# The last additions of a routed expert layer in another order, with ten constant matmuls at the end of the expert loop

## The chip, the cores and the metric

One Trainium2 chip, one core of it. The metric is the device time of one execution in microseconds (us), as a median over runs.

## The reference

2048 tokens of 256 numbers (32 sequences of 64). First a cross attention whose scores are over the feature axis, added to x; then a layer norm, a router that picks 8 of 64 experts for each token, and the experts with a capacity of 128 tokens each, added again:

```python
x = x + _L0_xattn_ref(_layernorm(x, axis=-1), ctx_2048, ctx_2048)
x = x + _L0_ffn_ref(_layernorm(x, axis=-1), router_weight, gate_proj, up_proj, down_proj)
...
h = jax.nn.silu(jnp.einsum('ecd,edi->eci', xe, gate_proj)) * jnp.einsum('ecd,edi->eci', xe, up_proj)
ye = jnp.einsum('eci,eid->ecd', h, down_proj)
contrib = jnp.where(valid[:, None], ye[se, posc], 0.0) * flat_w[order][:, None]
out = jnp.zeros((m, d), x.dtype).at[tok].add(contrib)
```

## The kernel before

The tokens lie in 16 tiles of 128 rows. A first part (to about 85 us) does attention, norm and routing for each tile and leaves three things: `x1`, the attention's result, in SBUF; a table of the normed rows in HBM (DRAM of the chip); and an index of which rows each expert takes. The change touches nothing there.

The expert loop (`step_e` of TensorE, VectorE and ScalarE, run over steps 0 to 67 by `run`) gathers an expert's rows with GpSimd, and pipelines one expert over four steps: the transpose at step e (L984), gate and up at e + 1 (L992), the second transpose at e + 2 (L1001), the down projection at e + 3 (L1014). An expert's result goes back to its tokens in one of three ways:

- Experts 14 to 61 are scattered with addition into two tables in HBM in turn, `sum0` and `sum1` (GpSimd, L448). The second to last scatter ends `sum0` (`FIRST_DONE`), the last `sum1` (`LAST_DONE`).
- Experts 0 to 13 are split into three bf16 parts (`ye_parts`) and added to the tiles by matmuls with 0/1 matrices (`token_hot`, L1024), 42 for each tile, spread over the loop; VectorE adds each tile (L636) and brings `x1` to the scale of the unnormalized shares at once (the factor `e_sum`).
- Experts 62 and 63 are the late group. Their parts come at the end of the loop, through a chain of ScalarE and VectorE steps (L804, L809, L655, L664), and `parts_ready` is raised for each. Then TensorE runs 6 matmuls for each of the 16 tiles (L1037), 96 in all, of which the first 3 need expert 62 alone and all others need both. Their results fill PSUM, one tile in each half bank, and `late_ready` counts the tiles.

Then the last additions. They are written for groups of 4 tiles (`WIDE`), g = 0 to 3, on VectorE, in an order written out by hand at the end of its program:

- `late_add(g)` (L694) adds the PSUM results of the group to `x1`. It waits for `late_ready` of its four tiles.
- `first_add(g)` (L703) adds the group's part of `sum0`, which SP loads back into SBUF.
- `last_add(g)` adds the part of `sum1`. For g = 0 and 1 it is one wide addition (L713), and ScalarE then multiplies each tile by `p_toprec` (`scale_last`, L821). For g = 2 and 3 ScalarE scales `x1` first (`scale_early`, L821 too), and `last_add` is four scalar_tensor_tensor (L718), one for each tile.

SP loads `sum0` once its last scatter has landed, in 8 transfers of two tiles (256 KB each, L337), and `sum1` behind it in 8 more. I number these 16 loads 0 to 15. So `first_add(g)` needs loads 2g and 2g + 1, and `last_add(g)` needs loads 8 + 2g and 9 + 2g. Then SP issues 8 stores of the output, 0 to 7, of two tiles each and in this order (L344): stores 0 to 3 wait for `last_scaled`, stores 4 to 7 for `last_added`. SP takes its instructions strictly one after the other, so a store whose data are ready still stands behind an earlier one that waits. The order on VectorE before:

```python
late_add(0); late_add(1); first_add(0); first_add(1); late_add(2); first_add(2)
last_add(0); late_add(3); first_add(3); last_add(1); last_add(2); last_add(3)
```

(Each is a line of its own in the file; so are ScalarE's `scale_early(2)`, `scale_last(0)`, `scale_early(3)`, `scale_last(1)`.)

TensorE's clock is granted by the chip at one of two levels, 1.2 or 2.4 GHz. The kernel already has matmuls on a constant tile of ones, with 384 columns each, in its first part and before the expert loop (L918, L958, L964); nobody reads what they write.

Of the kernel before, what the change touches and what calls it, by code (L numbers as in the profile page):

```python
# [7 lines left out]
P = 128  # L8
# [5 lines left out]
EXPERTS, INNER, TOPK = 64, 96, 8  # L14
# [26 lines left out]
SPIN_COLS = 384  # L41
# [2 lines left out]
SPIN_SCORES = ((4, 4), (3, 2))  # L44
SPIN_RANK = (6, 1)
SPIN_INDEX = (0, 1, 0, 34)
EPS = 1e-5
KEY = TOKENS
MARK = -3.0e38
# [12 lines left out]
def build(nc, tok, wgu, wd, wr, out):  # L62
# [6 lines left out]
    with ExitStack() as ctx:  # L69
        def sb(name, shape, dt=F32):  # L70
            return ctx.enter_context(nc.sbuf_tensor(name, shape, dt))

        def sem(name):
            return ctx.enter_context(nc.semaphore(name))
# [28 lines left out]
        ones = sb("ones", [P, P], F16)  # L103
# [56 lines left out]
        ps = ctx.enter_context(nc.psum_tensor("ps", [P, 8, 512], F32))  # L160
# [16 lines left out]
        def xeT_ps(e2):  # L177
            return ps[:, e2, 0:D]
# [20 lines left out]
        def late_wide(g):  # L199
            return ps[:, g * WIDE // 2:(g + 1) * WIDE // 2, :].rearrange("p b (c d) -> p (b c) d", d=D)  # L200

        def comb_ps(t2):
            return ps[:, 6 + t2, 0:D]

        def token_in(t2):
# [43 lines left out]
        late_in_ready, late_hot_ready, late_ready, late_added = map(sem, (  # L249
            "late_in_ready", "late_hot_ready", "late_ready", "late_added"))  # L250
        LAST = 8
        last_loaded = [tok_loaded[n * LAST:(n + 1) * LAST] for n in range(SUMS)]
        last_half = sem("last_half")
# [94 lines left out]
        def _(pool):  # L348
            def rstd(t, a, mv_ready, mv, ve_ready, ve, rstd_ready, out_, shift_ready, shift, times):

                pool.wait_ge(mv_ready, t + 1)
                pool.tensor_scalar(ve[:, a:a + 1], mv[:, a, 1:2], EPS, times, ALU.add, ALU.mult).then_inc(ve_ready, 1)  # L352
                pool.wait_ge(ve_ready, t + 1)
# [114 lines left out]
        def _(dve):  # L468
# [221 lines left out]
            def late_add(g):  # L690

                t = g * WIDE
                dve.wait_ge(late_ready, t + WIDE)
                dve.tensor_tensor(x1[:, t:t + WIDE, :], late_wide(g), x1[:, t:t + WIDE, :], ALU.add  # L694
                                  ).then_inc(late_added, 1)

            def first_add(g):

                t, n = g * WIDE, FIRST_DONE
                for c in range(t // w, (t + WIDE) // w):  # L700
                    dve.wait_ge(last_loaded[n][c], 2 * 16)
                dve.wait_ge(late_added, g + 1)
                dve.tensor_tensor(x1[:, t:t + WIDE, :], last[n][:, t:t + WIDE, :], x1[:, t:t + WIDE, :], ALU.add  # L703
                                  ).then_inc(last_half, 1)

            def last_add(g):

                t, n = g * WIDE, LAST_DONE
                for c in range(t // w, (t + WIDE) // w):
                    dve.wait_ge(last_loaded[n][c], 2 * 16)  # L710
                dve.wait_ge(last_half, g + 1)
                if g < POST:
                    dve.tensor_tensor(x1[:, t:t + WIDE, :], last[n][:, t:t + WIDE, :], x1[:, t:t + WIDE, :], ALU.add  # L713
                                      ).then_inc(last_summed, 1)
                else:
                    for u in range(t, t + WIDE):
                        dve.wait_ge(early_scaled, u - POST * WIDE + 1)
                        dve.scalar_tensor_tensor(x1[:, u, :], last[n][:, u, :], p_toprec[:, u:u + 1], x1[:, u, :],  # L718
                                                 ALU.mult, ALU.add).then_inc(last_added, 1)

            late_add(0)
            late_add(1)
            first_add(0)
            first_add(1)
            late_add(2)
            first_add(2)
            last_add(0)
            late_add(3)
            first_add(3)
            last_add(1)  # L730
            last_add(2)
            last_add(3)

# [1 line left out]
        def _(act):  # L735
# [82 lines left out]
            def scale(g, ready):  # L818

                for t in range(g * WIDE, (g + 1) * WIDE):  # L820
                    act.activation(x1[:, t, :], x1[:, t, :], ACT.Copy, scale=p_toprec[:, t:t + 1]).then_inc(ready, 1)  # L821

            def scale_early(g):

                act.wait_ge(last_half, g + 1)
                scale(g, early_scaled)

            def scale_last(g):

                act.wait_ge(last_summed, g + 1)  # L830
                scale(g, last_scaled)

            scale_early(2)
            scale_last(0)
            scale_early(3)
            scale_last(1)

        @block.tensor
        def _(pe):
# [81 lines left out]
            def step(s, ok):  # L921
# [29 lines left out]
                if s >= TILES - 2:  # L951
                    spin_late(SPIN_INDEX[s - TILES + 2])

# [7 lines left out]
            def spin_late(times):  # L961

                for _ in range(times):
                    pe.matmul(ps[:, 0, 0:SPIN_COLS], ones[:, :], ones[:, :].unsqueeze(1).broadcast_to([P, SPIN_COLS // P, P]),  # L964
                              start=True, stop=True)
# [3 lines left out]
                      start=True, stop=False)  # L969
# [5 lines left out]
            def step_e(s, ok):  # L975
                if ok(1) and s - 1 >= EARLY and (s - 1) % LATE == 0:
                    pe.wait_ge(late_loaded[(s - 1 - EARLY) // LATE], 32)
                if ok(0):

                    e, a, r = s, s % 2, s % XRING  # L980
                    pe.wait_ge(gathered[r], 16 * (e // XRING + 1))
                    reused(pe, xeT_copied, e, 2)
                    for c in range(DC):
                        mm = pe.transpose(xeT_ps(a)[:, c * P:(c + 1) * P], xe[:, r, c * P:(c + 1) * P], ident[:, :])  # L984
                    mm.then_inc(xeT_ready, 1)
                if ok(1):

                    e, a = s - 1, (s - 1) % 2
                    pe.wait_ge(xeT_copied, e + 1)
                    reused(pe, h_ready, e, 2)  # L990
                    for c in range(DC):
                        mm = pe.matmul(gu_ps(a), xeT[:, a, c * P:(c + 1) * P],  # L992
                                       wgu_sb[:, e % SLOTS, c * 2 * INNER:(c + 1) * 2 * INNER],
                                       start=(c == 0), stop=(c == DC - 1))
                    mm.then_inc(gu_ready, 1)
                if ok(2):

                    e, a = s - 2, (s - 2) % 2
                    pe.wait_ge(h_ready, e + 1)
                    reused(pe, hT_copied, e, 1)  # L1000
                    pe.transpose(hT_ps, h[:, a, :], ident[:, :]).then_inc(hT_ready, 1)  # L1001
                if ok(3):

                    e, a = s - 3, (s - 3) % 2
                    pe.wait_ge(hT_copied, e + 1)
                    if e <= HOT:
                        reused(pe, rest_ready, e, 2)
                    elif e <= COLD_END:
                        pe.wait_ge(ye_copied, e - HOT)
                        if e == COLD_END:  # L1010
                            pe.wait_ge(comb_added, TILES)
                    elif e >= COLD_END + 2:
                        pe.wait_ge(rest_ready, part_of(e) - 1)
                    pe.matmul(ye_ps(e), hT[:, a, :], wd_sb[:, e % SLOTS, :], start=True, stop=True  # L1014
                              ).then_inc(ye_ready, 1)
                for g in range(max(s - COMB, 0) * PER_STEP, min(max(s - COMB + 1, 0) * PER_STEP, TILES * HOT * PARTS)):

                    t, k = g // (HOT * PARTS), g % (HOT * PARTS)
                    if g == 0:
                        pe.wait_ge(parts_ready, HOT)  # L1020
                    if k == 0:
                        pe.wait_ge(token_hot_ready, t + 1)
                        reused(pe, comb_added, t, 2)
                    mm = pe.matmul(comb_ps(t % 2), token_hot[:, t % 2, k // PARTS, :], ye_parts[:, k // PARTS, k % PARTS, :],  # L1024
                                   start=(k == 0), stop=(k == HOT * PARTS - 1))
                    if k == HOT * PARTS - 1:
                        mm.then_inc(comb_ready, 1)

            run(step_e)

            for t in range(TILES):

                pe.wait_ge(late_hot_ready, t + 1)
                for k in range(LATE_HOT * PARTS):
                    if t == 0 and k % PARTS == 0:
                        pe.wait_ge(parts_ready, HOT + k // PARTS + 1)
                    mm = pe.matmul(late_ps(t), late_hot[t][:, k // PARTS, :], ye_parts[:, HOT + k // PARTS, k % PARTS, :],  # L1037
                                   start=(k == 0), stop=(k == LATE_HOT * PARTS - 1))
                mm.then_inc(late_ready, 1)
# [41 lines left out]
```

## Time and profile before

| what | us |
|---|---|
| median of 3 runs | 290.84 |
| lowest and highest run | 289.88, 292.75 |
| the profiled execution | 291.03 |
| its span, from its first to its last instruction | 289.3 |
| TensorE busy in the span | 267.6 |
| VectorE busy | 182.8 |

The span starts with the first instruction, and all times of the trace count from there. PE is a matmul, PEld the load of its stationary operand, DVE VectorE, ACT ScalarE, POOL GpSimd, SPq the queue from which SP issues transfers. In rows of the timeline the first number is the start, the second the length; merged rows give a count behind x. The program's tiles `tok_sb` and `wgu_sb` hold `x1` and, at the end, the loaded sums.

### The profile page before, as it was taken

The page shows a single profiled execution, that of the slowest core. Times are in us where ns is not written, and L with a number is a line of the kernel's source. Part 1 is how long each engine was busy: PE and PEld are TensorE (multiplying, and loading weights), DVE is VectorE, ACT ScalarE, POOL GpSimd, SP SyncE. Part 2 cuts the span into 40 slices and gives each one's busy share as a digit, 9 for nine tenths or more (in the row PEclk, how much of TensorE's full clock was granted, in tenths as well). Part 3 has the DMA queues.
Part 4 walks back from the last instruction along what each step waited for, and adds up shares of the span by engine and source line. Part 5 has one row for each costly group of instructions (what it writes and reads, how often), then busy time and mean ns, then how long its engine had stood idle before and what let it go on. Part 6 is the DMA issues. An engine that isn't in the chain of part 4 may idle for free.

```text
span 289.3 us, 6287 instructions
## 1 busy us (share of the span) xinstructions
PE 267.6 (93%) x1955; PEld 210.2 (73%) x1955; DVE 182.8 (63%) x550; ACT 144.4 (50%) x435; POOL 194.2 (67%) x259
## 2 busy tenths in 40 slices
PE   8999999999999899899999999999999999996910
PEld 3555665656666789788888888888888888884800
DVE  3789999999973489925554635454544444232793
ACT  2679898898840788433333332332333323331062
POOL 7576766766435777778777887878887888772000
PEclk9999999999999999999999999999999999998975
DMA  7999978976442598867668866778667545556976
GB/s 245 370 357 344 290 265 257 364 243 187 150 131 60 132 293 249 265 165 162 123 147 180 175 148 113 180 165 169 130 137 179 105 84 90 94 72 113 326 258 219
DMA packets 31776, 55.95 MB, mean 193 GB/s; under 512 B 3776, under 2 KB 18368, under 8 KB 31744
## 3 DMA queue, kind: packets, MB, share of 16 engines
q1 hardware_dynamic: 21952, 38.77, 41.4%
q0 software_dynamic: 9792, 16.78, 30.9%
q8 instruction: 16, 0.26, 0.4%
q14 instruction: 16, 0.13, 0.1%
HBM read 39.91 MB, written 15.63 MB: 192 GB/s over the span
## 4 chain that ended last, share of the span: by engine, by line
PE 68%; DVE 17%; issue 6%; ACT 5%; POOL 1%; DMA 1%; DVEq 0%; ACTq 0%; POOLq 0%
PE ps L1024 25%; PE ps L992 14%; PE ps L1014 9%; PE ps L984 5%; DVE sbias L483 4%; ACT probs L752 3%; PE ps L1001 3%; PE ps L903 2%; PE ps L964 2%; PE ps L1037 2%; DVE slot_hot L580 2%; PE ps L861 2%; DVE tok_sb L541 1%; DVE stats L545 1%; PE ps L848 1%
## 5 line engine op out<-in xcount | busy, mean ns | idle before, releaser
L448 POOL DMA_INDIRECT sum<-probs,index x46 | 72.4, 1574 | 16.7 <-issue 12.2
L1024 PE MATMUL ps<-tok_sb,token_hot 128*128 128x256 bf16 x672 | 80.7, 272 | 0.0
L433 POOL DMA_INDIRECT xe<-table,index x64 | 63.6, 994 | 23.2 <-issue 15.5
L1024 PEld LDWEIGHTS ps<-tok_sb,token_hot 128*128 128x128 bf16 x672 | 65.4, 97 | 13.4
L795 ACT ACTIVATE xeT<-ps 128x256 f32<-128x256 f32 x64 | 24.3, 382 | 71.1 <-PE ps L984 71.0
L642 DVE COPY hT<-ps 96x128 f32<-96x128 f32 x64 | 18.4, 287 | 62.3 <-PE ps L1001 62.0
L992 PE MATMUL ps<-wgu_sb,xeT 128*128 128x192 f32 x256 | 52.3, 327 | 0.3 <-ACT xeT L795 0.3
L992 PEld LDWEIGHTS ps<-wgu_sb,xeT 128*128 128x128 f32 x256 | 40.2, 190 | 0.5 <-ACT xeT L795 0.5
L1014 PE MATMUL ps<-wd_sb,hT 96*128 96x256 f32 x128 | 38.2, 381 | 0.1
L752 ACT ACTIVATE probs<-ps,sbias 128x256 f32<-128x256 f32 x64 | 29.4, 470 | 6.1 <-DVE sbias L483 6.0
L672 DVE TENSOR_TENSOR token_hot<-within,ps 128x1792 bf16<-128x1792 f16 x16 | 32.1, 2006 | 0.0
L814 ACT ACTIVATE probs<-ps 128x256 f32<-128x256 f32 x48 | 18.4, 383 | 15.2 <-PE ps L1014 14.0
L984 PE MATMUL ps<-ident,xe 128*128 128x128 f32 x128 | 24.3, 273 | 0.0
L800 ACT ACTIVATE sg<-ps 128x96 f32<-128x96 f32 x64 | 16.0, 250 | 15.9 <-PE ps L992 15.9
L648 DVE SCALAR_TENSOR_TENSOR h<-ps,xe,sg 128x96 f32<-128x96 f32 x64 | 19.5, 304 | 5.9 <-ACT sg L800 5.8
L848 PE MATMUL ps<-xn,tok_sb 64*128 64x256 f32 x128 | 21.9, 425 | 0.4 <-ACT xn L741 0.4
L1014 PEld LDWEIGHTS ps<-wd_sb,hT 96*128 96x128 f32 x128 | 19.4, 191 | 2.5 <-issue 0.2
L483 DVE TENSOR_REDUCE sbias<-ps 128x4 f32<-128x1024 f32 x16 | 19.5, 1216 | 2.1 <-PE ps L848 1.6
L352 POOL TENSOR_SCALAR ve<-mv 128x1 f32<-128x1 f32 x32 | 6.2, 194 | 20.1 <-DVE mv L555 17.1
L354 POOL TENSOR_TENSOR rstd<-ve,neg_half 128x1 f32<-128x1 f32 x32 | 17.6, 549 | 2.7
L1001 PE MATMUL ps<-ident,h 128*96 128x128 f32 x64 | 17.6, 275 | 1.7 <-DVE h L648 1.6
L984 PEld LDWEIGHTS ps<-ident,xe 128*128 128x128 f32 x128 | 16.4, 141 | 2.5 <-DMA xe<-table,index 0.4
(117 smaller groups left out, 404.8 us busy)
## 6 DMA issues: line engine op xcount, KB each, us to landing
wgu_sb<-in_wgu SPq DMA_DIRECT2D x32, 384.0 KB, 4.0
tok_sb<-in_tok SPq DMA_DIRECT2D x16, 384.0 KB, 5.7
wd_sb<-in_wd SPq DMA_DIRECT2D x32, 192.0 KB, 4.6
sum<-zeros SPq DMA_DIRECT2D x2, 2176.0 KB, 11.3
wgu_sb<-sum SPq DMA_DIRECT2D x16, 256.0 KB, 6.7
table<-row SPq DMA_DIRECT2D x16, 160.0 KB, 2.8
out_x<-tok_sb SPq DMA_DIRECT2D x8, 256.0 KB, 2.4
xe<-table,index POOLq DMA_INDIRECT x64, 3.5
```

Of the source, the lines that this page charges most:

```text
L433: pool.indirect_dma_start(xe[:, r, :], None, table, bass.IndirectOffsetOnAxis(ap=index[:, e:e + 1], axis=0)).then_inc(gathered[r], 16)
L448: pool.indirect_dma_start(sums[n], rows, ye[:, k % YRING, :], None, compute_op=ALU.add).then_inc(scattered[n], 16)
L483: dve.reduce_max(sbias[:, a, :], scores_ps(a).rearrange("p b (c d) -> p (b c) d", c=DC), axis=AX.X, negate=True).then_inc(sbias_ready, 1)
L672: dve.tensor_tensor(token_hot[:, t % 2, :, :], within[:, :].unsqueeze(1).broadcast_to([P, HOT, P]), token_in(t % 2)[:, t, :].unsqueeze(2). ...
L752: act.activation(probs[:, a, n * D:(n + 1) * D], scores_ps(a)[:, n // DC, (n % DC) * D:(n % DC + 1) * D], ACT.Exp, bias=sbias[:, a, n:n + ...
L795: act.activation(xeT[:, a, :], xeT_ps(a), ACT.Copy).then_inc(xeT_copied, 1)
L848: mm = pe.matmul(scores_ps(a)[:, b, c * D:(c + 1) * D], tok_sb[rows, t, D + c * P:D + (c + 1) * P], xn[rows, a, :], start=True, stop=True)
L984: mm = pe.transpose(xeT_ps(a)[:, c * P:(c + 1) * P], xe[:, r, c * P:(c + 1) * P], ident[:, :])
L992: mm = pe.matmul(gu_ps(a), xeT[:, a, c * P:(c + 1) * P], wgu_sb[:, e % SLOTS, c * 2 * INNER:(c + 1) * 2 * INNER], start=(c == 0), stop=(c ...
L1001: pe.transpose(hT_ps, h[:, a, :], ident[:, :]).then_inc(hT_ready, 1)
L1014: pe.matmul(ye_ps(e), hT[:, a, :], wd_sb[:, e % SLOTS, :], start=True, stop=True).then_inc(ye_ready, 1)
L1024: mm = pe.matmul(comb_ps(t % 2), token_hot[:, t % 2, k // PARTS, :], ye_parts[:, k // PARTS, k % PARTS, :], start=(k == 0), stop=(k == HOT ...
```

## The change

It reorders the last additions on VectorE, moves the waits with them (a group's `late_add` now follows its `first_add`, save for group 0, so ScalarE's early scaling waits for `late_added`), swaps two calls on ScalarE, and adds ten matmuls on ones: six behind step 66 of the expert loop (`SPIN_END`), which is behind the down projection of expert 63, and four behind the first three late matmuls (`SPIN_LATE`).

```diff
+SPIN_END = (0, 0, 6, 0)
+SPIN_LATE = 4
...
                 dve.wait_ge(late_ready, t + WIDE)
+                if g >= 1:
+                    dve.wait_ge(last_half, g + 1)
                 dve.tensor_tensor(x1[:, t:t + WIDE, :], late_wide(g), x1[:, t:t + WIDE, :], ALU.add
...
                     dve.wait_ge(last_loaded[n][c], 2 * 16)
-                dve.wait_ge(late_added, g + 1)
+                if g == 0:
+                    dve.wait_ge(late_added, 1)
...
                 dve.wait_ge(last_half, g + 1)
+                dve.wait_ge(late_added, g + 1)
...
             late_add(0)
-            late_add(1)
             first_add(0)
             first_add(1)
+            late_add(1)
+            first_add(2)
             late_add(2)
-            first_add(2)
             last_add(0)
+            last_add(1)
+            first_add(3)
             late_add(3)
-            first_add(3)
-            last_add(1)
             last_add(2)
             last_add(3)
...
             def scale_early(g):
-                act.wait_ge(last_half, g + 1)
+                act.wait_ge(late_added, g + 1)
...
             scale_early(2)
             scale_last(0)
+            scale_last(1)
             scale_early(3)
-            scale_last(1)
...
+                if s >= EXPERTS:
+                    spin_end(SPIN_END[s - EXPERTS])
+
+            def spin_end(times):
+                for _ in range(times):
+                    pe.matmul(ps[:, 4, P:P + SPIN_COLS], ones[:, :], ones[:, :].unsqueeze(1).broadcast_to([P, SPIN_COLS // P, P]),
+                              start=True, stop=True)
...
                     if t == 0 and k % PARTS == 0:
+                        if k > 0:
+                            spin_end(SPIN_LATE)
                         pe.wait_ge(parts_ready, HOT + k // PARTS + 1)
```

## Rows read from the trace of the kernel before

**Rows 1.** Chain that ended last, in order of time: start, us, what.

```profile
263.92 6.77 PE ps L1037 x45
```

**Rows 2.** Timeline from 262 us to the end: TensorE, VectorE and ScalarE.

```profile
262.60 0.49 PE L1037 MATMUL ps<-tok_sb,slot_hot 128*128 128x256 bf16 x3 [1.47 <-DVE tok_sb L655]
263.92 4.79 PE L1037 MATMUL ps<-tok_sb,slot_hot 128*128 128x256 bf16 x27 [0.83 <-DVE tok_sb L655]
267.73 1.23 DVE L694 TENSOR_TENSOR tok_sb<-ps,tok_sb 128x1024 f32<-128x1024 f32 x1 [3.87 <-PE ps L1037]
...
270.71 1.22 DVE L694 TENSOR_TENSOR tok_sb<-ps,tok_sb 128x1024 f32<-128x1024 f32 x1 [1.75 <-PE ps L1037]
271.85 2.35 DVE L703 TENSOR_TENSOR tok_sb<-wgu_sb,tok_sb 128x1024 f32<-128x1024 f32 x2
...
272.47 1.47 PE L1037 MATMUL ps<-tok_sb,expert_tok 128*128 128x256 bf16 x12
...
273.78 1.47 PE L1037 MATMUL ps<-tok_sb,vT 128*128 128x256 bf16 x12
274.12 1.22 DVE L694 TENSOR_TENSOR tok_sb<-ps,tok_sb 128x1024 f32<-128x1024 f32 x1
...
275.47 1.22 DVE L703 TENSOR_TENSOR tok_sb<-wgu_sb,tok_sb 128x1024 f32<-128x1024 f32 x1
276.61 1.22 DVE L713 TENSOR_TENSOR tok_sb<-wgu_sb,tok_sb 128x1024 f32<-128x1024 f32 x1
276.73 3.30 ACT L821 ACTIVATE tok_sb<-tok_sb,p_toprec 128x256 f32<-128x256 f32 x8 [13.32 <-DVE tok_sb L703]
...
280.35 3.30 ACT L821 ACTIVATE tok_sb<-tok_sb,p_toprec 128x256 f32<-128x256 f32 x8 [0.33 <-DVE tok_sb L703]
281.37 3.25 DVE L718 SCALAR_TENSOR_TENSOR tok_sb<-wgu_sb,p_toprec,tok_sb 128x256 f32<-128x256 f32 x8
```

**Rows 3.** The loads of the sums (L337): issue durations min/median/max; first and last start; landing.

```profile
L337 SPq DMA_DIRECT2D wgu_sb<-sum x16: 326/442/1518, 263.1 to 272.3; - x16
...
DMA to landing us min/median/max: 3.1/6.7/7.2
```

**Rows 4.** Timeline of SP's queue: loads 1, 3 and 9 as they are issued.

```profile
263.43 1.52 SPq L337 DMA_DIRECT2D wgu_sb<-sum  x1
...
265.47 0.43 SPq L337 DMA_DIRECT2D wgu_sb<-sum  x1
...
268.90 0.52 SPq L337 DMA_DIRECT2D wgu_sb<-sum  x1
```

**Rows 5.** DMA view of the same loads 1, 3 and 9: us from issue to landing.

```profile
wgu_sb<-sum SPq DMA_DIRECT2D x1, 256.0 KB, 6.9
...
wgu_sb<-sum SPq DMA_DIRECT2D x1, 256.0 KB, 6.1
...
wgu_sb<-sum SPq DMA_DIRECT2D x1, 256.0 KB, 6.6
```

**Rows 6.** The stores of the output (L344), as rows 3.

```profile
L344 SPq DMA_DIRECT2D out_x<-tok_sb x8: 372/441/693, 279.3 to 285.7; - x8
...
DMA to landing us min/median/max: 2.2/2.4/3.2
```

**Rows 7.** Timeline of SP's queue: store 3 as it is issued.

```profile
283.68 0.37 SPq L344 DMA_DIRECT2D out_x<-tok_sb  x1
```

**Rows 8.** Windows of 2 us: engines' busy us, PEclk, DMA share, GB/s.

```profile
262.00:264.00 2.00, 0.57 (x4) 0.31 (x5) 1.28 (x3) 0.65 (x2) 1.51 (x1) 1.00 0.28 46
264.00:266.00 2.00, 2.00 (x15) 1.55 (x16) 0.00 (x0) 0.00 (x0) 0.00 (x0) 0.72 0.89 182
266.00:268.00 2.00, 2.00 (x11) 1.40 (x10) 0.27 (x1) 0.00 (x0) 0.00 (x0) 0.50 0.71 173
```

**Rows 9.** Timeline of TensorE: constant matmuls, and the down projections of experts 62 and 63.

```profile
76.66 0.82 PE L958 MATMUL ps<-ones 128*128 128x384 f16 x4
...
260.02 1.10 PE L1014 MATMUL ps<-wd_sb,hT 96*128 96x256 f32 x4
```

## The prediction

> **What bounds the kernel now.** I read the chain that ended last, in order of time, then the timeline of its last 27 us, then SP's queue and the landings of its transfers, and last the windows with the granted clock. In the chain the expert loop is TensorE's, and the change leaves it alone. From 263.92 the chain lies on the late matmuls, 45 of them, 6.77 us [rows 1], and from 270.71 to the end on VectorE's last additions and the stores. The reader is to see four things there.
>
> First, VectorE. Its first late addition runs at 267.73, after an idle time of 3.87 that a matmul ended; the second starts at 270.71, again after a wait for TensorE; from then on VectorE has no wait for TensorE any more [rows 2]. A wide addition starts 1.13 to 1.14 behind the one before it (270.71 to 271.85, 275.47 to 276.61). Where it waits for the very addition ahead of it, the distance is 1.35 (274.12 to 275.47: `first_add(2)` waits for `late_add(2)`). Call the two 1.13 and 1.35. The eight narrow operations take 3.25 and end at 284.62 [rows 2].
>
> Second, the stores. The last is issued at 285.7, though its data were ready at 284.62, and takes 3.2 to land where the quickest takes 2.2 [rows 6]. Store 3 left at 283.68 [rows 7], held by ScalarE, whose second run of eight scalings is 280.35 to 283.65 [rows 2]. Stores 4 to 7 follow it as fast as SP issues, one in (285.7 - 283.7) / 4 = 0.5 us, and pile up. So about 1.1 us in SP's queue and 1.0 in landing are lost behind VectorE. The span ends at 289.3, 0.4 after the last landing (285.7 + 3.2 = 288.9).
>
> Third, the loads of the sums. The 16 are issued between 263.1 and 272.3 [rows 3]. Load 1 is issued at 263.43 and lands 6.9 later, at 270.3; load 3 at 265.47 + 6.1 = 271.6; load 9 at 268.90 + 6.6 = 275.5 [rows 4, 5]; load 15 at 272.3 + 7.2 = 279.5 [rows 3]. From load 1 on they land (275.5 - 270.3) / 8 = 0.65 apart. In the order of before none is late: `first_add(0)` runs at 271.85.
>
> Fourth, the clock. It is granted in full in 262 to 264, where TensorE works 0.57 of 2 us, and falls to half (1.2 GHz) during 264 to 266 [rows 8].
>
> **The change part by part.** *The ten matmuls.* Four with 384 columns take 0.82 at 2.4 GHz, of which one alone is about 0.33, so one adds 0.16 [rows 9]. The six stand behind the down projections (issued from 260.02, done by 261.1 [rows 9]) and ahead of the first late matmul at 262.60 [rows 2]: 6 x 0.16 = 1.0, and at half clock twice that, 2.0, against a gap of about 2.1 from the last issue. The four fall between the first three late matmuls (262.60, 3 x 0.11) and 263.92, when both parts are there: 0.65 in a gap of 1.0; at half clock 1.3, which costs 0.3. So on TensorE's path they cost 0 to 0.3, and I take 0, since the clock is still full there [rows 8]. If that cover is gone, 0.3 on the first late addition, which has slack below.
>
> What they can give: 12 late matmuls take 1.31 at full clock (272.47 to 273.78 [rows 2]), 0.109 each. From 263.92 the fourth tile would be done after 21 of them, at 263.92 + 20 x 0.109 + 0.27 = 266.4 in place of 267.73; group 1 at 269.0 (now 270.7), group 2 at 271.6, group 3 at 274.2. I take it that the clock holds.
>
> Beside this stands the Trainium skill, TensorE: Matmul & The Clock Gate, "What's actually happening": a clock gate halves the engine's clock when it has been idle, and activity releases it. By that rule the late matmuls are all at full clock, and by the row of before alone half of them might still not be; the trace agrees so far as the fall after the idle stretch goes. The sum below comes out the same by either, because neither ends a wait there.
>
> *The new order.* VectorE now does late 0, first 0, first 1, late 1, first 2, late 2, last 0, last 1, first 3, late 3, last 2, last 3. Behind late 0 the engine stands at `first_add(0)`, which needs load 1: 270.3. Everything else on VectorE is queued behind it. I keep the landings of before, since SP's program up to the stores is the same. Then, with 1.35 where an addition waits for the one ahead of it (late 1, late 2 and late 3 each wait for the first addition of their group; before, this was so twice, now three times):
>
> first 0 at 270.37; first 1 at 271.6 (load 3, 0.1 later than VectorE could); late 1 at 272.96; first 2 at 274.09; late 2 at 275.44; last 0 at 276.57 (load 9 came at 275.5); last 1 at 277.70 (load 11, at 275.5 + 2 x 0.65 = 276.8); first 3 at 278.83; late 3 at 280.18; last 2 at 281.31; the end 3.25 later, 284.56.
>
> That is 284.62 before: VectorE gains 0.06. It starts the block of first additions 1.5 earlier, but has `late_add(1)` still ahead of it (1.13) and one dependent pair more (0.22), and 0.1 of waiting for load 3. The late matmuls aren't late anywhere: 269.0 or 270.7 against 272.96, 271.6 or 273.3 against 275.44. So the ten matmuls hide nothing that decides.
>
> *ScalarE and the stores.* Here the order pays. ScalarE needs about 0.40 a tile (8 in 3.30 with the last's 0.49 [rows 2]), and starts 1.26 behind the start of the addition that it waits for (275.47 to 276.73). Early scaling of group 2 from 275.44 + 1.26 = 276.7 to 278.3; group 0 to 279.9; group 1 (summed at 277.70 + 1.26 = 279.0) to 281.5; early scaling of group 3 from 281.5 to 283.1, in time for the last four narrow operations, which begin at 282.9 and need one tile of it at a time. Stores 0 to 3 then go at 279.2, 280.0, 280.8 and 281.6, the last in place of 283.68. Stores 4 to 7 each go as two tiles are done: 282.2, 283.0, 283.8, 284.65. They are 0.8 apart, more than the 0.65 that such a block takes in the loads, so each lands in about 2.2: the last at 286.9, and the span ends 0.4 later at 287.3. That is 2.0 less than 289.3: 1.05 from SP's queue, 0.95 from landing. For this gain the bounds are 0 (a pile up remains, whatever its cause) and 2.1 (last issue at 284.6, landing 2.2); I take 2.0.
>
> **The sum.** The profiled execution took 291.03, the median of the runs is 290.84. 291.03 - 2.0 = 289.0 on its own terms, and 290.84 - 2.0 = 288.8 against the median. Predicted: 288.8, 0.7% less. A measurement of this kernel tells about 1% from no change, which is 2.9 us.
>
> The cost that the trace can't fix is when load 1 lands in the new kernel. Load 0 took 3.1, which is the minimum, and load 1 took 6.9. With 3.1 for load 1 as well it lands at 266.5, and by the spacing of 0.65 load 3 at 267.8, load 9 at 271.7, load 15 at 275.6. From the other side, a load took 7.2 at most: 270.6. I take 270.3 as in the row, since issue and bytes are the same.
>
> **The rivals.**
>
> *The loads land early.* Then VectorE is bound by the late matmuls and by itself: late 0 at 266.4, first 0 at 267.75, first 1 at 268.9, late 1 at 270.2, first 2 at 271.4, late 2 at 272.7, last 0 at 273.8, last 1 at 275.0, first 3 at 276.1, late 3 at 277.45, last 2 at 278.6, end 281.8: 2.7 more, 291.03 - 4.7 = 286.3. For it: the wide spread between loads 0 and 1, so something held part of load 1 that may be elsewhere next time. Against it: a DMA share of 0.89 and 0.71 in these windows [rows 8] at only 180 GB/s says the transfers were slow, not waiting. Something between, load 1 at 269, is likelier: 287.5. In this case alone the clock counts: at half clock late 0 stays at 267.73 and the end is 1.3 later, 287.6.
>
> *The clock falls nevertheless.* With the loads of before this changes nothing, 288.8 to 289.0. It would show that the ten matmuls do not do what they are for, and no more.
>
> *No gain.* The chain on VectorE is a little longer than worked out (three dependent pairs, two waits more in front of each late addition), or stores collide. A longer chain of 1 to 2 us eats it: 290 to 291.
>
> *Slower.* `first_add(0)` now stands at the head of VectorE's queue with late 1 to 3 behind it. The order of before could bear load 1 until 271.85; the new one can't bear a moment, and the end moves with it one for one. The point from which it is slower is load 1 at 270.3 + 2.0 = 272.3. What could do it: TensorE reads SBUF at double speed in 264 to 268 while the loads write there, or another split among the transfers. Landing with load 6 (0.65 x 5 later, 273.6) costs 3.3: 291.03 - 2.0 + 3.3 = 292.3. Against it: the longest load took 7.2.
>
> **How the numbers follow.** Forecast 0.50; the clock falls, same time, 0.08; loads earlier 0.22; no gain 0.12; slower 0.08. The range goes from 286.7, which leaves out only the end of the early loads, to 290.4, which leaves out the slower case and half of no gain. Faster by over 1% (below 287.9) is most of the early loads and a fringe of the forecast, 0.30. Slower by over 1% (above 293.7) is the far part of the slower case, 0.03. Within 1% is the rest, 0.67.
>
> **What would show it.** Right: `first_add(0)` starts within 0.1 of the landing of load 1, VectorE idle before it for 2 to 3 us; VectorE ends near 284.6; stores 0 to 3 are all out before 282, and the last store is issued within 0.1 of VectorE's end and lands in 2.2 to 2.4; clock 1.00 from 264 to 268. Wrong: `first_add(0)` follows late 0 at once, or VectorE ends more than 1 us from 284.6, or stores 4 to 7 still follow each other at 0.5, or a difference that arises ahead of 260 us.

## The result and the profile after

| | us |
|---|---|
| before, median of 14 runs | 291.16 |
| changed kernel, median of 14 runs | 288.58 (287.71 to 290.42) |
| ratio | 0.9916, 95% interval 0.9896 to 0.9936 |
| profiled execution, its own time and span | 288.42, 286.7 |

Predicted were 288.8 and 0.7% less; measured are 288.58 and 0.84% less, with an interval of 0.64 to 1.04%. The timeline of the changed kernel from 255 us to the end (L698 is `late_add`, L708 `first_add`, L719 and L724 `last_add`, L827 ScalarE's scaling, L1040 the constant matmuls, L1053 the late ones) answers [rows 2]:

```profile
261.46 1.14 PE L1040 MATMUL ps<-ones 128*128 128x384 f16 x6
...
263.42 0.81 PE L1040 MATMUL ps<-ones 128*128 128x384 f16 x4
...
264.42 3.12 PE L1053 MATMUL ps<-tok_sb,slot_hot 128*128 128x256 bf16 x27 [0.19 <-DVE tok_sb L657]
266.92 1.22 DVE L698 TENSOR_TENSOR tok_sb<-ps,tok_sb 128x1024 f32<-128x1024 f32 x1 [2.56 <-PE ps L1053]
...
268.53 1.23 DVE L708 TENSOR_TENSOR tok_sb<-wgu_sb,tok_sb 128x1024 f32<-128x1024 f32 x1 [0.38 <-DMA wgu_sb<-sum]
270.83 1.23 DVE L708 TENSOR_TENSOR tok_sb<-wgu_sb,tok_sb 128x1024 f32<-128x1024 f32 x1 [1.08 <-DMA wgu_sb<-sum]
...
272.16 1.23 DVE L698 TENSOR_TENSOR tok_sb<-ps,tok_sb 128x1024 f32<-128x1024 f32 x1
...
275.88 6.49 ACT L827 ACTIVATE tok_sb<-tok_sb,p_toprec 128x256 f32<-128x256 f32 x16 [11.97 <-DVE tok_sb L698]
278.03 1.22 DVE L708 TENSOR_TENSOR tok_sb<-wgu_sb,tok_sb 128x1024 f32<-128x1024 f32 x1
278.41 5.73 SPq L346 DMA_DIRECT2D out_x<-tok_sb  x8
279.35 1.23 DVE L698 TENSOR_TENSOR tok_sb<-ps,tok_sb 128x1024 f32<-128x1024 f32 x1
280.49 3.25 DVE L724 SCALAR_TENSOR_TENSOR tok_sb<-wgu_sb,p_toprec,tok_sb 128x256 f32<-128x256 f32 x8
```

The reader is to see three things. VectorE now waits for DMA ahead of both first additions, where before it waited for TensorE alone. ScalarE's sixteen scalings are one run of 6.49 without a gap; before they were two of 3.30 with a gap between them. And the eight stores are one run of 5.73. The last was issued at 283.8, as VectorE ended (280.49 + 3.25 = 283.74), and landed in about 2.5, between the 2.2 and 2.9 of this view of the stores, which answers [rows 6]:

```profile
L346 SPq DMA_DIRECT2D out_x<-tok_sb x8: 372/373/428, 278.4 to 283.8; - x8
...
DMA to landing us min/median/max: 2.2/2.7/2.9
```

The windows of the changed kernel, which answer [rows 8], have the clock in full from 262 to 268. The last line, with the DMA engines at a share of 1.00, is that of the stores:

```profile
262.00:264.00 2.00, 1.50 (x11) 0.76 (x9) 0.99 (x4) 1.04 (x3) 1.12 (x1) 1.00 0.58 66
264.00:266.00 2.00, 1.81 (x17) 1.42 (x16) 0.36 (x1) 0.00 (x0) 0.43 (x1) 1.00 0.38 69
266.00:268.00 2.00, 2.00 (x21) 1.80 (x19) 1.08 (x1) 0.00 (x0) 0.00 (x0) 1.00 1.11 302
...
280.00:282.00 2.00, 0.00 (x0) 0.00 (x0) 2.00 (x5) 2.00 (x6) 0.00 (x0) 0.50 1.00 326
```

The late matmuls come in two batches: 3 that need expert 62 alone, and the others from the moment at which both parts are there. Where the 2.6 between the two spans (289.3 and 286.7) lie: the second batch started 0.5 later (263.92 and 264.42). This lies ahead of the change, since the last down projections already started 0.5 later (260.02 and 260.52), and the first constant matmul only at 261.46. From there VectorE's end is 1.38 nearer (284.62 - 263.92 = 20.70, and 283.74 - 264.42 = 19.32), the last store's issue follows at once (1.1 less), and it lands 0.7 sooner (3.2 and 2.5). -0.5 + 1.38 + 1.07 + 0.7 = 2.65. These are two executions of many; what of it belongs to the kernel is for the experiments to say.

### The profile page after: what moved, and what is told of

It reads as the page before. It is cut to its first block, busy times and chain, and to the rows that moved or that the text cites. A ratio compares the mean times of both kernels' runs of the same rounds, so it can differ in the third digit from the quotient of the medians.

```text
span 286.7 us, 6312 instructions
## 1 busy us (share of the span) xinstructions
PE 267.1 (93%) x1965; PEld 210.0 (73%) x1965; DVE 183.0 (64%) x550; ACT 144.6 (50%) x435; POOL 194.5 (68%) x259
## 4 chain that ended last, share of the span: by engine, by line
PE 56%; DVE 16%; DMA 8%; issue 8%; POOL 5%; ACT 4%; SPq 2%; DVEq 0%; ACTq 0%; POOLq 0%
PE ps L1030 24%; PE ps L998 12%; PE ps L1020 8%; DVE sbias L485 5%; PE ps L990 4%; POOL xe L435 3%; ACT probs L758 3%; DMA sum<-probs,index 3%; DVE slot_hot L582 2%; DMA wgu_sb<-sum 2%; PE ps L1007 2%; PE ps L909 2%; SPq L339 2%; DMA xe<-table,index 2%; DVE tok_sb L543 1%
## 5 line engine op out<-in xcount | busy, mean ns | idle before, releaser
L356 POOL TENSOR_TENSOR rstd<-ve,neg_half 128x1 f32<-128x1 f32 x32 | 18.2, 567 | 2.7
```

## The experiments

Twelve kernels in three batches, each batch on one chip beside runs of the kernel before. Ratios are to the kernel before of the same batch; between batches it is the ratios that should be compared, since the kernel before itself differs by up to 0.7 us. The order of VectorE is written in short: L for `late_add`, F for `first_add`, A for `last_add`, with the group's number. Before: L0 L1 F0 F1 L2 F2 A0 L3 F3 A1 A2 A3. Changed: L0 F0 F1 L1 F2 L2 A0 A1 F3 L3 A2 A3.

| kernel | median us | ratio (95%) |
|---|---|---|
| before in batch 1 | 291.20 | |
| e1_no_ones | 288.82 | 0.9927 (0.9895 to 0.9960) |
| e2_ones_only | 290.23 | 0.9967 (0.9942 to 0.9992) |
| e3_group1_early | 289.42 | 0.9935 (0.9908 to 0.9962) |
| e4_turns_only | 290.47 | 0.9974 (0.9949 to 0.9999) |
| before in batch 2 | 291.62 | |
| d1_old_late_loads | 292.59 | 1.0029 (1.0001 to 1.0058) |
| d2_new_late_loads | 291.32 | 0.9998 (0.9970 to 1.0025) |
| v1_late1_in_gap | 289.02 | 0.9914 (0.9880 to 0.9948) |
| v2_gpsimd_first3 | 289.13 | 0.9923 (0.9894 to 0.9953) |
| before in batch 3 | 290.93 | |
| a2_changed_again | 289.07 | 0.9935 (0.9905 to 0.9965) |
| v3_group0_early | 288.03 | 0.9900 (0.9871 to 0.9929) |
| v4_group0_early_no_gpsimd | 288.51 | 0.9909 (0.9878 to 0.9940) |
| v5_all_early | 288.37 | 0.9918 (0.9886 to 0.9950) |

### The parts one by one

**e1, without the ten matmuls.**

```diff
-SPIN_END = (0, 0, 6, 0)
-SPIN_LATE = 4
+SPIN_END = (0, 0, 0, 0)
+SPIN_LATE = 0
```

> The changed kernel without its ten constant matmuls (the new order alone). Theory A (the gain is the early finish of group 1 on ScalarE and with it the stores' queue; TensorE is nowhere late): the clock falls to half for some 3 us, the first late addition comes 1.3 us later, about when load 1 lands, and load 3 still decides the second: within 0.5 us of the changed kernel, 2.1 to 2.6 us below before. Rival B (the clock carries the gain): 1.3 us or more slower than the changed kernel.

Measured 0.9927, 2.1 us below before and within 0.3 us of the changed kernel's median. Rival B, that the clock carries the gain, falls. The windows of e1 show that the clock did fall in its profiled execution:

```profile
264.00:266.00 2.00, 1.16 (x7) 0.64 (x6) 0.67 (x2) 0.39 (x1) 1.55 (x1) 0.78 0.47 67
266.00:268.00 2.00, 2.00 (x12) 1.39 (x10) 0.00 (x0) 0.00 (x0) 0.00 (x0) 0.50 0.77 110
```

Its timeline shows that this wasn't what the end waited for. L0 came late, 4.13 behind the start of the second batch (265.18) and not 2.50, and F0 followed it. But then F1 still waited for load 3, which landed at 273.18:

```profile
269.31 1.23 DVE L698 TENSOR_TENSOR tok_sb<-ps,tok_sb 128x1024 f32<-128x1024 f32 x1 [4.19 <-PE ps L1053]
...
270.67 1.23 DVE L708 TENSOR_TENSOR tok_sb<-wgu_sb,tok_sb 128x1024 f32<-128x1024 f32 x1
273.27 1.23 DVE L708 TENSOR_TENSOR tok_sb<-wgu_sb,tok_sb 128x1024 f32<-128x1024 f32 x1 [1.38 <-DMA wgu_sb<-sum]
```

This execution took 290.88, 2.1 more than e1's median. Of the 2.5 by which its span is longer than the changed kernel's, 0.8 lies ahead of the second batch, and 1.7 came with load 3, 8.0 behind the start of the batch and not 6.3.

**e2, the ten matmuls alone**, in the kernel before.

```diff
+SPIN_END = (0, 0, 6, 0)
+SPIN_LATE = 4
...
+                if s >= EXPERTS:
+                    spin_end(SPIN_END[s - EXPERTS])
...
+                        if k > 0:
+                            spin_end(SPIN_LATE)
```

> The kernel before with the ten constant matmuls and nothing else. Theory A: the clock stays at full level, the late matmuls end 2 us earlier, VectorE starts its first additions when load 1 and 3 land, but stores 4 to 7 still pile up behind store 3: 0 to 1 us below before. Rival B: 1.3 to 2.6 us below before.

Measured 0.9967: 1.0 us, at the edge of Theory A's 0 to 1. The stores' view of e2 has the pile up as before, the last store at 285.3 though VectorE ended at 284.23 (280.98 + 3.25), and the longest landing 3.2:

```profile
L346 SPq DMA_DIRECT2D out_x<-tok_sb x8: 372/440/702, 278.5 to 285.3; - x8
...
DMA to landing us min/median/max: 2.2/2.4/3.2
```

**e3, group 1 finished early and nothing else.**

```diff
             last_add(0)
+            last_add(1)
             late_add(3)
             first_add(3)
-            last_add(1)
...
             scale_last(0)
+            scale_last(1)
             scale_early(3)
-            scale_last(1)
```

> The kernel before with last_add(1) moved directly behind last_add(0) and scale_last(1) ahead of scale_early(3); late and table groups in their old order, no constant matmuls. Theory A: VectorE ends when it did (same 12 additions, two dependent pairs), store 3 leaves 2 us earlier, the last store within 0.1 us of VectorE's end: 2.0 us below before. Rival C (what pays is that the table groups take turns with the late groups): 0 to 0.5 us below before.

Measured 0.9935, 1.8 us. Two calls moved, one on VectorE and one on ScalarE, bring most of the gain (1.1 to 2.7 by the interval). In its stores' view the last goes at 283.7, with VectorE's end at 283.67 (280.42 + 3.25), and no landing is over 2.9:

```profile
L344 SPq DMA_DIRECT2D out_x<-tok_sb x8: 372/372/389, 278.3 to 283.7; - x8
...
DMA to landing us min/median/max: 2.2/2.5/2.9
```

**e4, the complement**: the changed kernel with group 1 put back.

```diff
             last_add(0)
-            last_add(1)
             first_add(3)
             late_add(3)
+            last_add(1)
...
             scale_last(0)
-            scale_last(1)
             scale_early(3)
+            scale_last(1)
```

> The changed kernel with last_add(1) and scale_last(1) put back to their old places behind first_add(3)/late_add(3) and scale_early(3); constant matmuls kept, groups still in turn. Theory A: stores 4 to 7 pile up again at 0.5 us each and the last lands in 3 us: 0 to 0.9 us below before. Rival C: 2 us or more below before.

Measured 0.9974, 0.7 us, and as the timeline of e4 shows, the pile up is back. ScalarE has two runs again, and the stores stretch over 7.12:

```profile
276.01 3.30 ACT L827 ACTIVATE tok_sb<-tok_sb,p_toprec 128x256 f32<-128x256 f32 x8 [12.44 <-DVE tok_sb L698]
...
278.54 7.12 SPq L346 DMA_DIRECT2D out_x<-tok_sb  x8
...
279.61 3.30 ACT L827 ACTIVATE tok_sb<-tok_sb,p_toprec 128x256 f32<-128x256 f32 x8 [0.30 <-DVE tok_sb L698]
280.62 3.25 DVE L724 SCALAR_TENSOR_TENSOR tok_sb<-wgu_sb,p_toprec,tok_sb 128x256 f32<-128x256 f32 x8
```

The four together: with the matmuls in both, turns make no difference that can be told (e2 290.23, e4 290.47); without them in either, neither (e3 289.42, e1 288.82, intervals that overlap). Group 1 early is worth 1.8 alone and, on top of the rest, 1.4 to 1.9 by the medians (e4 against the changed kernel: 290.47 and 288.58 or 289.07) or 1.1 to 1.7 by the ratios. The matmuls are worth 1.0 in the old order; in the new one -0.2 to 0.3 by the ratios (e1 against the changed kernel's 0.9935 and 0.9916), which is not told from nothing.

One thing the four leave open is the clock in the runs without a profile. For each run the mean granted clock over its span is known, and the time of the kernel before goes with it. Of its 72 runs in the three batches, 20 have a mean of 0.983 or more and a median time of 289.9; 25 have 0.977 to 0.982 and 291.2; 27 are below 0.977, with 292.5. All 22 runs of the changed kernel (14, and 8 of a2) are at 0.983 or more. So the matmuls seem to keep away the long executions of the old order: e2's shortest run (289.5) is no shorter than the shortest of before (289.3). The same can be seen, in single runs, without the matmuls in the other orders: the longest run of e1 (291.24) and that of e3 (290.82) have the lowest clocks of theirs, 0.973 and 0.972. That the clock is the cause isn't shown. The mean also counts the stretch behind TensorE's last matmul, at half clock in every trace, and nothing tells where the clock fell in these runs. Group 1's worth doesn't hang on it, since e4 and the changed kernel both have the matmuls.

### Does the new order suffer from late loads?

```diff
                 sp.wait_ge(scattered[n], 16 * SCATTERS[n])
+                if n == FIRST_DONE:
+                    sp.wait_ge(late_ready, WIDE)
```

> The kernel before with the ten constant matmuls, and SP issues the loads of the sums only once the first four late tiles are done (late_ready at 4, about 2.8 us later than otherwise). Partner of d2. Theory A: the first additions of the old order start some 2.7 us later than in e2, VectorE's end moves by 2 to 2.7 us, the stores still pile up: 2 to 2.7 us above e2_ones_only.

> The changed kernel with the same delay of the loads. Theory A: the two orders differ by the early finish of group 1, so the new order stays 1.5 to 2.6 us faster than d1 although first_add(0) now stands at the head of VectorE's queue; 2.5 to 2.9 us above the changed kernel. Rival D (the head of the queue makes the new order fragile: my slower case): the advantage over d1 shrinks below 0.5 us or turns round.

Both have this edit: d1 is e2's kernel with it, d2 the changed one. The first load was issued at 267.3 (d1) and 266.8 (d2) in place of 264.0. Both orders lost about what was expected (d1 2.4 above e2, d2 2.3 to 2.7 above the changed kernel; by the ratios, as the batches differ, 1.8, and 1.8 to 2.4). The new one stayed 1.27 us faster than d1 in the same batch, a little under the 1.5 to 2.6 that I expected, and what e2 and the changed kernel differ by too (290.23 against 288.58 or 289.07). Rival D falls for this delay: the head of the queue is exposed, but the old order is exposed at nearly the same place (its F1, which waited 1.87 for DMA in d1). In d2, load 1 landed at 270.3 all the same, since it took 3.1; it was load 3 that came late, at 273.4. A load 1 that lands late by itself wasn't run. The timeline of d2 has F0 and F1, both behind the DMA:

```profile
270.31 1.23 DVE L710 TENSOR_TENSOR tok_sb<-wgu_sb,tok_sb 128x1024 f32<-128x1024 f32 x1 [2.34 <-DMA wgu_sb<-sum]
...
273.53 1.23 DVE L710 TENSOR_TENSOR tok_sb<-wgu_sb,tok_sb 128x1024 f32<-128x1024 f32 x1 [1.99 <-DMA wgu_sb<-sum]
```

### Versions that go on from the change

**v1**: `late_add(1)` ahead of `first_add(1)` (L0 F0 L1 F1 F2 L2 A0 A1 F3 L3 A2 A3), with the waits exchanged for group 1.

```diff
             first_add(0)
-            first_add(1)
             late_add(1)
+            first_add(1)
```

> The changed kernel with late_add(1) ahead of first_add(1), in the stretch in which VectorE waits for load 3 (1.1 us in the changed kernel's trace). Theory A (the loads' landing sets VectorE's start, then VectorE is back to back): VectorE ends 0.6 us earlier and so does the run. Rival E (the DMA engines are the bound once stores run at a share of 1.0): 0 to 0.2 us.

Measured 0.9914, where the changed kernel had 0.9916 and, as a2, 0.9935. Theory A's 0.6 us is less than what these intervals (about 1 us to either side) can tell, so v1 decides neither for it nor for Rival E. Its profiled execution cannot show the gap filled, because in it load 1 took 7.0 to land and there was no gap between F0 and F1 to fill: F0 waited 3.06 for it, and L1 and F1 followed.

```profile
266.89 1.22 DVE L698 TENSOR_TENSOR tok_sb<-ps,tok_sb 128x1024 f32<-128x1024 f32 x1 [2.56 <-PE ps L1053]
271.18 1.23 DVE L708 TENSOR_TENSOR tok_sb<-wgu_sb,tok_sb 128x1024 f32<-128x1024 f32 x1 [3.06 <-DMA wgu_sb<-sum]
272.32 1.22 DVE L698 TENSOR_TENSOR tok_sb<-ps,tok_sb 128x1024 f32<-128x1024 f32 x1
```

**v2**: v1, and F3 on GpSimd.

```diff
+            pool.wait_ge(comb_added, TILES)
+            t = 3 * WIDE
+            for c in (6, 7):
+                pool.wait_ge(last_loaded[FIRST_DONE][c], 2 * 16)
+            pool.tensor_tensor(x1[:, t:t + WIDE, :], last[FIRST_DONE][:, t:t + WIDE, :], x1[:, t:t + WIDE, :], ALU.add
+                               ).then_inc(pool_half, 1)
```

> v1 with first_add(3) on GpSimd, which is idle then (its 128x256 addition takes 0.61 us, so some 2.4 us for 128x1024, from load 7's landing). Theory A: VectorE saves one wide addition and a dependent pair, 1.35 us; ScalarE's sixteen scalings then end at about VectorE's end and bound it: 1.0 to 1.6 us below v1 minus what the stores' transfers take back (8 x 0.75 us from the first): 0.8 to 1.2 us below v1. Rival E: 0 to 0.3 below v1. Against both: GpSimd's addition slows VectorE's beside it and nothing is gained.

Measured 289.13 against v1's 289.02: nothing. Theory A missed here, and what the last sentence of the expectation names was seen: an addition of VectorE stood still beside GpSimd's. The timeline and the view of L728, `last_add` of group 0 and 1:

```profile
273.37 1.22 DVE L707 TENSOR_TENSOR tok_sb<-ps,tok_sb 128x1024 f32<-128x1024 f32 x1
273.43 2.35 POOL L473 TENSOR_TENSOR tok_sb<-wgu_sb,tok_sb 128x1024 f32<-128x1024 f32 x1 [9.83 <-DMA wgu_sb<-sum]
...
274.69 3.30 DVE L728 TENSOR_TENSOR tok_sb<-wgu_sb,tok_sb 128x1024 f32<-128x1024 f32 x2
```

```profile
L728 DVE TENSOR_TENSOR tok_sb<-wgu_sb,tok_sb x2: 1210/1688/2167, 274.7 to 276.8; 128x1024 f32<-128x1024 f32 x2
```

The first of the two, at 274.69, took 2.17 instead of 1.21; GpSimd's ended at 275.78. And the stores pile up once more: the longest landing is 3.5. In this execution, the shortest run of v2 (288.09), VectorE still ended 15.66 behind the start of L0, against 16.82 in the changed kernel; but the last store then took 3.4 to land and not 2.5. The standstill and the landings fit the missing gain; neither was taken away alone.

```profile
L347 SPq DMA_DIRECT2D out_x<-tok_sb x8: 372/441/1002, 277.8 to 282.5; - x8
...
DMA to landing us min/median/max: 2.2/2.9/3.5
```

**a2**, the changed kernel as it is, in the third batch.

> The changed kernel once more, beside the next three on their chip: 2.0 to 2.6 us below before. The open question is load 1's landing, which took 6.9 us in the kernel before, 4.0 in the changed one, 7.0 in v1: if it is drawn anew in each execution, first_add(0) starts at its landing whatever it is, and everything behind moves with it or with load 3.

0.9935, 1.9 us below before, a little less than the 2.0 to 2.6 expected. Load 1 took 4.4 (issued 265.36), F0 started at 269.84, 0.1 behind its landing; F1 at 271.69, 0.1 behind that of load 3.

**v3**: v2 with group 0 scaled early and finished by narrow operations. **v4**: the same without GpSimd. **v5**: v3 with group 1 too. The edit that all three share (the tuple is (0, 2, 3) for v3 and v4, (0, 1, 2, 3) for v5, where `scale_early(1)` also takes the place of `scale_last(1)`; the waits of the stores follow the tuple):

```diff
-POST = 2
+EARLY_SCALED = (0, 2, 3)
...
-                if g < POST:
+                if g not in EARLY_SCALED:
...
-                        dve.wait_ge(early_scaled, u - POST * WIDE + 1)
+                        if u % w == 0:
+                            dve.wait_ge(last_loaded[n][u // w], 2 * 16)
+                        dve.wait_ge(early_scaled, EARLY_SCALED.index(g) * WIDE + u - t + 1)
...
+            scale_early(0)
             scale_early(2)
-            scale_last(0)
             scale_last(1)
```

> v2 (GpSimd does first_add(3), late_add(1) in the gap) with group 0 scaled early on ScalarE and finished by four narrow operations, so stores 0 and 1 wait for VectorE alone. Theory F (behind VectorE the run is bound by the store transfers, 8.1 us from the first store's issue in v2): store 0 leaves about 2 us earlier (275.6 on v2's time), the stores are spread, the last lands in 2.3 instead of 3.4: 1.2 to 1.7 us below v2. Rival G (VectorE's end alone counts, it is the same or 0.2 later): no change against v2.

> v3 with first_add(3) back on VectorE, so v1 with group 0 scaled early. Theory F: VectorE ends 0.5 us later than v1 (four narrow for one wide addition), the last store lands in 2.2 instead of 2.5: 0 to 0.3 us above v1. It separates the GpSimd step from the early stores.

> v3 with group 1 scaled early too: all sixteen tiles finish by narrow operations and no store waits for ScalarE. VectorE has 0.5 us more work than in v3 and ends that much later; stores 2 and 3 leave 1.2 us earlier. Theory F: the same as v3 to 0.5 us above it, since v3's last store no longer queues.

v3 is 288.03, the lowest median of all, 1.0 below the changed kernel in the same batch and 1.1 below v2 in another; v4 288.51 and v5 288.37 lie between. Their intervals overlap with one another and with the changed kernel's, so an order among them isn't shown; that all are faster than before is. Theory F's path isn't shown either: in v3's profiled execution store 0 left at 278.5 and not at 275.6, because load 1 took 5.6 and because VectorE stood beside GpSimd once more; in v4's and v5's it left at 276.5 and 276.9. Of v4 I expected 0 to 0.3 above v1; its ratio, 0.9909, can't be told from v1's 0.9914. The timeline and the view of the narrow operations of v3:

```profile
274.74 3.03 POOL L474 TENSOR_TENSOR tok_sb<-wgu_sb,tok_sb 128x1024 f32<-128x1024 f32 x1 [10.43 <-DMA wgu_sb<-sum]
275.67 1.23 DVE L708 TENSOR_TENSOR tok_sb<-ps,tok_sb 128x1024 f32<-128x1024 f32 x1
276.81 2.43 DVE L737 SCALAR_TENSOR_TENSOR tok_sb<-wgu_sb,p_toprec,tok_sb 128x256 f32<-128x256 f32 x4
```

```profile
L737 DVE SCALAR_TENSOR_TENSOR tok_sb<-wgu_sb,p_toprec,tok_sb x12: 468/471/1243, 276.8 to 284.2; 128x256 f32<-128x256 f32 x12
```

## Why the prediction was right, point by point

- *The ten matmuls fit their gaps and hold the clock.* Right. Six run from 261.46 to 262.60, against a first late matmul at 263.10; four end at 264.23, ahead of 264.42. The clock is 1.00 from 262 to 268. The first 27 matmuls of the second batch took 3.12, where before they took 4.79 [rows 2].
- *They decide nothing in the new order.* Right as far as can be measured (e1): in its profiled execution the clock fell and F1 waited for load 3 even so. In the old order they are worth about 1.0 (e2). That this is because L1 stands ahead of F0 there fits e2's trace, where L1 started at 269.43 (270.71 before), but wasn't tested by itself. That the clock always falls without them is not so: in e3 it stayed full (1.00 in 264 to 266 with 1.36 busy), with no constant matmuls.
- *VectorE gains 0.06.* This is the term that was mis-sized: 1.38 from the start of the second batch of late matmuls. I kept the landings of before, load 1 after 6.9 and load 3 after 6.1. In the changed kernel they took 4.0 and 4.9. Load 3 came 270.75 - 264.42 = 6.3 behind the start of that batch, where before it was 271.6 - 263.92 = 7.7: 1.3 of the 1.38. The mechanism was as told: F0 starts 0.1 behind load 1, F1 0.1 behind load 3, and from F1 to the end the chain took 283.74 - 270.83 = 12.91, predicted 284.56 - 271.6 = 12.96, with three distances of about 1.33 between dependent additions. How soon VectorE ends is a matter of the execution as well: e3, in the old order of late and first additions, ended 19.03 behind the start of its second batch with the clock in full, where before it was 20.70 with the clock halved.
- *2.0 from SP's queue and the landing.* The queue's 1.05 came in full (1.07). Of the landing's 0.95, 0.7 came: the last store took 2.5 and not 2.2. The step that failed is that stores 0.8 apart don't meet: they landed after 2.2 to 2.9, at a DMA share of 1.00 in 280 to 282. That the full DMA engines are the reason fits, and wasn't tested. Sum predicted 2.0, found 1.8.
- *The rival "loads early"* with 287.5 to 286.3 is in part what the profiled execution was; its own 288.42 includes 0.5 lost ahead of the change. (Its 287.5, for load 1 at 269, is 287.7 in its own terms: 289.0 - 1.3.) The landing of load 1 is not a property of the kernel: in the profiled executions it took 6.9 (before), 4.0 and 4.4 (the changed kernel twice), 4.1, 5.5, 5.3, 4.5 (e1 to e4), 7.0 (v1), 4.3 (v2), 5.6, 6.1, 4.6 (v3 to v5). I should have given it a spread, not a value from one row. So the nearness of 288.8 to 288.58 is in part luck: VectorE's 1.38 in place of 0.06 was in part offset by the 0.5 ahead of the change and the 0.25 missing in the landing, and the changed kernel's second batch of runs gave 1.9 below before where the first gave 2.6.
- *The slower rival* needed load 1 at 272.3. No profiled execution had it: the latest was 271.06 (v1). d2 doesn't reach it either, as its load 1 landed at 270.25; it shows that the new order stays ahead when load 3 comes 1.8 later than predicted. What it would cost with load 1 at 272.3 or later stays open. The cause that I named for it, TensorE at full clock beside the loads, was there in the changed kernel (1.00, DMA share 1.11 in 266 to 268), and load 1 took 4.0.
- *The signs.* As named: F0 0.1 behind load 1; VectorE's end at 283.74, within 1 us of 284.6; stores 0 to 3 out before 282 (store 4 left at 281.4); the last store 0.03 behind VectorE's end; the clock. Not as named: VectorE was idle before F0 for 0.38 (1.60 in a2) and not 2 to 3, because load 1 came sooner, and the last store landed in 2.5 and not 2.2 to 2.4.

## What to carry to other kernels

Look for stores that are ready and stand behind one that isn't: here one store that ScalarE held until 283.68 cost about 1.8 us at the end, and two moved calls took them back (e3). A ready list per store (who finishes it, when, and what stands ahead of it on that engine) shows it, where a look at the busiest engine doesn't. And before work goes to an idle engine, ask what the busy one shares with it. Last, read a transfer's landing from several executions before it goes into a sum: load 1 took 4.0 us in one and 7.0 in another.

## What the runs showed of the hardware

**VectorE waits for GpSimd where both add from SBUF.** In v2 a VectorE addition of two SBUF tiles, started at 274.69 beside GpSimd's (273.43 to 275.78), took 2.17 instead of 1.21. In v3 one of 0.47 took 1.24 and ended 0.3 behind GpSimd's end (278.05 and 277.77). An addition with one input in PSUM ran beside it in its usual 1.22 (v2, 273.37). It works both ways: in v3 GpSimd's, begun at 274.74 while VectorE was in such an addition (F1 and F2, 273.21 to 275.57), took 3.03 and not 2.35. The Trainium skill, SBUF — State Buffer, "Who interferes with whom", says that VectorE and GpSimd share a port pair under an exclusive lock, and that a VectorE instruction with two SBUF inputs contends for it with a GpSimd instruction that reads SBUF, while one with at most one SBUF input does not. The trace agrees, with these numbers, for additions in fp32. It also shows the later one standing still until the other ends, rather than both running slower: 2.17 is 1.09 to GpSimd's end and 1.08 after it.

**Where the loads' delay comes from stays open.** In the twelve profiled executions that issued the loads as before, load 1 took 4.0 to 7.0, with the last scatter issued 1.4 to 2.3 us ahead of it and, where its landing is known, still in flight. In d2 the last scatter had landed (262.32 + 3.8 = 266.1) when load 1 was issued at 267.15, and it took 3.1, though load 3 took 5.3 there too. d1 had 3.3 for load 1, issued 3.4 behind its last scatter, whose landing isn't known. This fits the last scatter as the cause of load 1's spread; nothing was run that takes only the scatter away.
